# Graph-attention scores: five stages, attention vectors in four column groups, and the softmax halves spread over four last turns

### What does this kernel compute?

```python
h = jnp.maximum(_layernorm(x, axis=-1), 0.0)
...
def _L1_gnn_ref(H, W_lin, W_val, a, W_out, A0, src, dst):
    Xq = (H @ W_lin.T).reshape(bt, n, h, dh)
    Xv = (H @ W_val.T).reshape(bt, n, h, dh)
    Qs = Xq[:, src]
    Kt = Xq[:, dst]
    e = jnp.einsum('behd,hd->beh', jax.nn.leaky_relu(Qs + Kt, LRELU_SLOPE), a)
    e = e + jnp.log(A0[src, dst] + EPS)[None, :, None]
    m = jax.ops.segment_max(e_t, src, num_segments=n)
    ex = jnp.exp(e_t - m[src])
    attn = ex / denom[src]
```

### Which lines change?

The scores of a pair are formed by four matmuls whose results go to rows 0, 32, 64 and 96 of one PSUM bank, with the attention vectors widened to 32 columns by zeros, in place of four matmuls that write 4 rows of four banks. ScalarE then copies them with one activation of 128 x 512 instead of two of 4 x 1024, and the store has four DMAs a pair instead of two. The bank is now that of the h transposes of lane 1, so that these wait for the copy, and the product for queries and values waits for the leaky relu rather than for the copied scores. `scores` has five stages instead of four: relu, transposes of h and their copies are done one turn after the statistics; queries, values and edge sums in the turn after that; the leaky relu and the scores in a fifth. The order of the steps on each engine is another one. The softmax halves are dealt out one a turn over the last four turns (shift 0, weigh 0, shift 1, shift 2), and then weigh 1, shift 3 in the first turn of `layers` and weigh 2, weigh 3 in its second.

```diff
     y = [t[:, 0:CH] for t in lane[:PAIR]]
-    sc = [t[0:HEADS, CH:3 * CH] for t in lane[:PAIR]]
+    sc = lane[0][:, CH:2 * CH]
+    rows = [(l, j, (2 * l + j) * Q32) for l in range(PAIR) for j in range(2)]
...
-                if name == "statistics":
+                if name == "add":
                     for l in range(PAIR):
                         v.wait_ge(S["yT"], mark(k, l))
                         xs = x[:, bass.ds(of_pair(k, l), CH)]
                         link.mark(nc.vector.tensor_tensor(xs, xs, first[l][:, 0, :], ALU.add))
+                if name == "statistics":
                     link.sync()
                     v.sem_inc(T["passed_v"], 1)
                     norm_statistics(nc, link, N, x, k).then_inc(S["var"], 1)
                 if name == "scale":
+                    if not (isinstance(k, int) and k == 0):
+                        v.wait_ge(S["h"], mark(k - 1, PAIR - 1))
...
-                if name == "weigh" and isinstance(k, int) and k > PAIRS - 3:
-                    softmax_weigh(nc, v, link, T, M, k - (PAIRS - 2))
-                if name == "shift" and isinstance(k, int) and PAIRS - 4 < k < PAIRS - 1:
-                    softmax_shift(nc, v, link, T, M, k - (PAIRS - 3))
-            piped(v, 4, [(3, "z"), (3, "weigh"), (1, "statistics"), (1, "scale"), (2, "qv"), (3, "shift"), (0, "y")], run, link, PAIR + NORM_STATISTICS + NORM_SCALE + PAIR)
+                if name == "softmax" and isinstance(k, int) and k >= PAIRS - 4:
+                    if k == PAIRS - 3:
+                        softmax_weigh(nc, v, link, T, M, 0)
+                    else:
+                        softmax_shift(nc, v, link, T, M, {PAIRS - 4: 0, PAIRS - 2: 1, PAIRS - 1: 2}[k])
+            piped(v, 5, [(4, "z"), (1, "add"), (3, "qv"), (1, "statistics"), (1, "scale"), (4, "softmax"), (0, "y")], run, link, PAIR + NORM_STATISTICS + NORM_SCALE + PAIR)
...
-                    if name == f"s {l}":
-                        if l == 0:
-                            a.wait_ge(S["stored"], k * (16 * PAIR))
-                        a.wait_ge(S["s"], mark(k, l))
-                        nc.scalar.activation(sc[l][:, :], second[l][0:HEADS, :, :].rearrange("p k c -> p (k c)"), ACT.Copy).then_inc(S["sk"], 1)
+                if name == "s":
+                    a.wait_ge(S["stored"], k * (16 * STREAMS))
+                    a.wait_ge(S["s"], k + 1)
+                    nc.scalar.activation(sc[:, :], first[PAIR - 1][:, 1, :], ACT.Copy).then_inc(S["sk"], 1)
...
-            piped(a, 4, [(2, "hT"), (3, "keep"), (3, "s 0"), (3, "s 1"), (1, "root"), (2, "qv 0"), (1, "h 0"), (2, "qv 1"), (1, "h 1"), (2, "z"),
-                         (3, "exp")], run)
+            piped(a, 5, [(2, "h 0"), (3, "qv 0"), (2, "h 1"), (3, "qv 1"), (4, "keep"), (4, "s"), (2, "hT"), (1, "root"), (3, "z"), (4, "exp")], run)
...
                     if name == "yT":
+                        if l == 0 and not (isinstance(k, int) and k == 0):
+                            p.wait_ge(S["var"], k)
                         p.wait_ge(S["y"], mark(k, l))
...
                     if name == "hT":
                         p.wait_ge(S["h"], mark(k, l))
+                        if l == PAIR - 1 and not (isinstance(k, int) and k < 2):
+                            p.wait_ge(S["sk"], k - 1)
...
                         p.wait_ge(S["hTk"], mark(k, l))
                         if not (isinstance(k, int) and k == 0):
-                            p.wait_ge(S["sk"], mark(k - 1, l))
+                            p.wait_ge(S["leak"], mark(k - 1, l))
...
-                    if name == "s":
-                        p.wait_ge(S["leak"], mark(k, l))
-                        for j in range(2):
-                            last = nc.tensor.matmul(second[l][0:HEADS, j, :], T["ahead"][:, :], zl[l][:, j * CH:(j + 1) * CH], start=True, stop=True)
-                        last.then_inc(S["s"], 1)
+                if name == "s":
+                    p.wait_ge(S["leak"], mark(k, PAIR - 1))
+                    for l, j, row in rows:
+                        last = nc.tensor.matmul(first[PAIR - 1][row:row + Q32, 1, :], T["ahead"][:, :], zl[l][:, j * CH:(j + 1) * CH], start=True, stop=True)
+                    last.then_inc(S["s"], 1)
...
-            piped(p, 4, [(1, "yT"), (2, "hT"), (3, "s"), (2, "qv"), (2, "z"), (3, "flip")], run)
+            piped(p, 5, [(1, "yT"), (3, "qv"), (4, "s"), (2, "hT"), (3, "z"), (4, "flip")], run)
...
-                for l in range(PAIR):
-                    sp.wait_ge(S["sk"], mark(k, l))
-                    sp.dma_start(scratch[bass.ds(k * (PAIR * GB) + l * GB, GB), :, :].rearrange("b h e -> h b e"),
-                                 sc[l][:, :].rearrange("h (b e) -> h b e", b=GB)).then_inc(S["stored"], 16)
+                sp.wait_ge(S["sk"], k + 1)
+                for l, j, row in rows:
+                    sp.dma_start(scratch[bass.ds(k * (PAIR * GB) + l * GB + j * (GB // 2), GB // 2), :, :].rearrange("b h e -> h b e"),
+                                 sc[row:row + HEADS, :].rearrange("h (b e) -> h b e", b=GB // 2)).then_inc(S["stored"], 16)
...
                 if name == "softmax" and isinstance(k, int) and k < 2:
-                    for g in (2, 3):
-                        (softmax_weigh if k else softmax_shift)(nc, v, link, T, M, g)
+                    if k:
+                        softmax_weigh(nc, v, link, T, M, 2)
+                        softmax_weigh(nc, v, link, T, M, 3)
+                    else:
+                        softmax_weigh(nc, v, link, T, M, 1)
+                        softmax_shift(nc, v, link, T, M, 3)
...
                 if name == "exp" and isinstance(k, int) and k == 0:
-                    for g in (2, 3):
-                        softmax_exp(nc, a, M, g)
+                    softmax_exp(nc, a, M, 3)
```

More of the change, by code:

```diff
@@ L48 @@
 LTURNS = P // (LB * LLANES)
+Q32 = 32
+STREAMS = 2 * PAIR
 NB = P // LB
@@ L1271, in run @@
                         nc.scalar.activation(zl[l][:, :], second[l][:, :, :].rearrange("p k c -> p (k c)"), ACT.Copy).then_inc(S["zk"], 1)
-                    if name == f"s {l}":
-                        if l == 0:
-                            a.wait_ge(S["stored"], k * (16 * PAIR))
-                        a.wait_ge(S["s"], mark(k, l))
-                        nc.scalar.activation(sc[l][:, :], second[l][0:HEADS, :, :].rearrange("p k c -> p (k c)"), ACT.Copy).then_inc(S["sk"], 1)
+                if name == "s":
+                    a.wait_ge(S["stored"], k * (16 * STREAMS))
+                    a.wait_ge(S["s"], k + 1)
+                    nc.scalar.activation(sc[:, :], first[PAIR - 1][:, 1, :], ACT.Copy).then_inc(S["sk"], 1)
                 if name == "keep" and isinstance(k, int) and k == PAIRS - 1:
                     softmax_keep(nc, a, T, M, first[0][:, 0, :], 0)
-                if name == "exp" and isinstance(k, int) and PAIRS - 4 < k < PAIRS - 1:
-                    softmax_exp(nc, a, M, k - (PAIRS - 3))
-            piped(a, 4, [(2, "hT"), (3, "keep"), (3, "s 0"), (3, "s 1"), (1, "root"), (2, "qv 0"), (1, "h 0"), (2, "qv 1"), (1, "h 1"), (2, "z"),
-                         (3, "exp")], run)
+                if name == "exp" and isinstance(k, int) and k >= PAIRS - 4 and k != PAIRS - 3:
+                    softmax_exp(nc, a, M, {PAIRS - 4: 0, PAIRS - 2: 1, PAIRS - 1: 2}[k])
+            piped(a, 5, [(2, "h 0"), (3, "qv 0"), (2, "h 1"), (3, "qv 1"), (4, "keep"), (4, "s"), (2, "hT"), (1, "root"), (3, "z"), (4, "exp")], run)
         @block.tensor
@@ L1391, in softmax_shift @@
         v.wait_ge(M["shifted"], g)
-        v.wait_ge(M["weighted"], min(g, 2))
+        v.wait_ge(M["weighted"], max(g - 1, 1))
     link(nc.vector.tensor_tensor(s, s, T["logw"][:, :], ALU.add))
@@ L1403, in softmax_weigh @@
     if g:
+        v.wait_ge(M["shifted"], min(g + 2, GROUPS))
         v.wait_ge(M["weighted"], g)
@@ L1432, in softmax_load @@
 def softmax_load(sp, M, scratch, g, n, loaded):
-    sp.wait_ge(M["stored"], 16 * PAIR * (g + n) * (PAIRS // GROUPS))
+    sp.wait_ge(M["stored"], 16 * STREAMS * (g + n) * (PAIRS // GROUPS))
     rows = scratch[g * (P // GROUPS):(g + n) * (P // GROUPS), :, :]
@@ L1507, in run @@
                         if isinstance(k, int):
-                            v.wait_ge(M["stored"], 16 * PAIR * PAIRS)
+                            v.wait_ge(M["stored"], 16 * STREAMS * PAIRS)
                         else:
@@ L2014, in build @@
             ("st1", [P, 2, 3 * TURNS * LANES], F32), ("st2", [P, 1, 3 * TURNS * LANES], F32), ("bn1", [P, 2, 2], F32), ("bn2", [P, 2, 1], F32),
-            ("Wqv", [P, 2 * P], F32), ("ahead", [P, HEADS], F32), ("L1_Wout", [P, P], F32),
+            ("Wqv", [P, 2 * P], F32), ("ahead", [P, Q32], F32), ("L1_Wout", [P, P], F32),
             ("L2_W1", [P, P], F32), ("L2_b1", [P, 1], F32), ("L2_W2", [P, P], F32), ("L2_b2r", [P, 1, P], F32),
@@ L2106, in layout @@
     src, dst = np.asarray(a["L1_gnn_src"]), np.asarray(a["L1_gnn_dst"])
```

(2 more changed lines are left out.)

### Where does the old version spend its time?

One profiled execution on the slowest core, in us unless ns is written; L12 is line 12 of the kernel. 1 busy time (PEld: TensorE's weight loads), 2 busy tenths in 40 slices (PEclk: granted clock), 3 DMA queues, 4 the chain that ended last, 5 costly groups with the idle time before them and its releaser, 6 DMA issues. The chain is left out here.

```text
span 2120.8 us, 36004 instructions
## 1 busy us (share of the span) xinstructions
PE 1788.9 (84%) x9123; PEld 1401.7 (66%) x9135; DVE 1662.3 (78%) x6975; ACT 1218.7 (57%) x2962; POOL 121.9 (6%) x343
## 2 busy tenths in 40 slices
PE   3688899988857873699979999996898889889884
PEld 2576677766633331466657888885788778878874
DVE  5899999999998987777786666664787887787773
ACT  1155555555536764477745666665666666666662
POOL 0001110111000000100011211200000000000000
PEclk7555555555559997799999999998899999999996
DMA  4200000000000000000001112111001110110111
GB/s 109 72 1 0 0 0 0 0 0 0 0 1 1 1 1 1 1 3 8 5 4 21 20 29 60 20 29 26 35 10 32 41 18 24 40 41 6 36 21 21
DMA packets 48381, 39.02 MB, mean 18 GB/s; under 512 B 6365, under 2 KB 41886, under 8 KB 48030
## 3 DMA queue, kind: packets, MB, share of 16 engines
q1 hardware_dynamic: 48286, 37.89, 8.5%
HBM read 20.57 MB, written 17.30 MB: 18 GB/s over the span
## 5 line engine op out<-in xcount | busy, mean ns | idle before, releaser
L1837 ACT ACTIVATE x<-ls_gates,ls_lbias 128x256 f32<-128x256 f32 (+2 forms) x624 | 304.5, 564 | 71.3 <-PE ls_gates L1799 44.6
L1766 PE MATMUL ls_gates<-ls_Xhi,ls_Wih_hi 128*128 128x256 f32 (+2 forms) x624 | 212.0, 352 | 55.4 <-DVE ls_Xhi L1936 45.4
L1766 PE MATMUL ls_gates<-ls_Xhi,ls_Wih_lo 128*128 128x256 f32 (+2 forms) x624 | 207.6, 345 | 0.0
L644 ACT ACTIVATE eig_mu<-eig_pS,tiny 128x1 f32<-128x1 f32 x126 | 32.9, 261 | 243.2 <-PE eig_pS L711 243.2
L1766 PEld LDWEIGHTS ls_gates<-ls_Xhi,ls_Wih_hi 128*128 128x128 f32 x624 | 126.9, 203 | 68.6 <-DVE ls_Xhi L1936 49.8
L1883 ACT ACTIVATE x<-x 128x512 f32<-128x512 f32 (+2 forms) x144 | 70.2, 488 | 127.6 <-DVEq L1922 127.6
L1766 PE MATMUL ls_gates<-ls_Xlo,ls_Wih_hi 128*128 128x256 f32 (+2 forms) x624 | 141.2, 345 | 2.3 <-DVE ls_Xlo L1941 2.0
L718 PE MATMUL eig_pP<-IAQ,eig_u 128*128 128x128 f32 x252 | 97.1, 486 | 43.7 <-DVE eig_u L495 41.8
L1559 ACT ACTIVATE g_lane<-g_B 128x512 f32<-128x512 f32 x128 | 76.4, 597 | 98.6 <-PE g_B L1641 44.1
L1766 PEld LDWEIGHTS ls_gates<-ls_Xhi,ls_Wih_lo 128*128 128x128 f32 x624 | 127.0, 204 | 8.0
L718 PEld LDWEIGHTS eig_pP<-IAQ,eig_u 128*128 128x128 f32 x252 | 61.0, 301 | 101.0 <-DVE eig_u L495 101.0
(11 more groups left out here) (491 smaller groups left out, 4903.6 us busy)
## 6 DMA issues: line engine op xcount, KB each, us to landing
rest<-x SPq DMA_DIRECT2D x128, 64.0 KB, 2.4
x<-rest SPq DMA_DIRECT2D x8, 1024.0 KB, 4.9
out<-x SPq DMA_DIRECT2D x256, 32.0 KB
x<-in_Wih SPq DMA_DIRECT2D x1, 1024.0 KB, 4.8
x<-in_Whh SPq DMA_DIRECT2D x1, 1024.0 KB, 6.6
scratch<-g_lane SPq DMA_DIRECT2D x32, 16.0 KB
L_W<-in_L_W SPq DMA_DIRECT2D x2, 128.0 KB
g_sm_s<-scratch SPq DMA_DIRECT2D x1, 256.0 KB, 2.6
```

The lines of the kernel that those rows point to most:

```text
L1766: return nc.tensor.matmul(G[l][:, q, 0:n].rearrange("p (w b) -> p w b", b=LB), Wx[w][:, w0 + q * P:w0 + (q + 1) * P], view(X(i, l, part), ...
L1837: return nc.scalar.activation(g[l][GATE[q]][:, 0:n], G[l][:, GATE[q], 0:n], ACT.Tanh if q == "g" else ACT.Sigmoid, bias=bias[:, (skip - 1) ...
```

### How long did it take before?

| what | value |
|---|---|
| median of 3 runs | 2124.47 us (2123.39 to 2129.48) |
| the profiled execution, its own time | 2122.59 us |
| its span | 2120.8 us |
| TensorE busy over the span | 1788.9 us (84%) |
| VectorE busy | 1662.3 us (78%) |
| ScalarE busy | 1218.7 us (57%) |
| the steps y of `scores` (VectorE, 32 of them) | started from 862.6 to 1045.8 us |

### What was expected?

TensorE, busy 24.80 of 25.00 us, was taken to set the pace in the scores stage; 2124.5 - 20 (turns) + 5 (drain) = 2109.5 us, so 2110 us predicted, 2092 to 2129 in 8 of 10 cases.

### Did it help?

The kernel now needs 0.67% less time.

| kernel | median us | lowest to highest | ratio to the kernel before (95% interval) |
|---|---|---|---|
| before | 2124.74 (4 runs) | 2123.39 to 2129.48 | 1 |
| changed | 2112.05 (4 runs) | 2110.45 to 2113.07 | 0.9933 (0.992 to 0.9947) |

The change makes the kernel 12.7 us faster; 2110 us was predicted. The profiled execution of the changed kernel took 2113.07 us and its span is 2111.3 us, 9.5 us less than the span of before.

A forecast was written before the change was run, and what follows sets the result against it.

The forecast's parts named there:

- the turns: Scores stage: one turn falls by 1.3 us, from 12.72 to about 11.4; over some 15 turns 20 us less.
- the drain: End of the scores stage: a fifth stage adds a short serial turn, leaks 2.36 and last scores 2.2, together about 5 us.
- all four groups abreast: Scores on TensorE: if all four column groups ran fully abreast, the VectorE chain would stop the gain near 2095 us.
- the four products of the scores run side by side in four column groups: Scores on TensorE: products in different groups overlap, cutting eight instructions of 0.44 us each to 2.2 us in all.
- groups that do not overlap: Scores on TensorE, strongest opposing case: eight steps stay, fifth stage and new waits come on top, 2133 us; slower 0.13.
- the staircase: Scores on TensorE: a product's two instructions follow each other, issue order kept; five steps rather than eight, 2.2 us.
- TensorE sets the pace: Scores stage: TensorE is busy 24.80 of 25.00 us at a granted clock of 1.00 and bounds the stage.
- over 6 us of slack in 25: Scores stage: VectorE, busy 18.56 us, and ScalarE, busy 19.06, have room and should follow a shorter turn.
- a chain through VectorE: One scores turn: leak, products, h transposes, root, scale, y is nearly as long as the shortened turn of about 11.4 us.
- the moved softmax halves: Softmax around the end of scores and start of layers: halves are moved, not removed, so counted as zero.

### Why was the prediction right?

The time of the changed kernel, 2112.05 us, lies 2 us from the 2110 us predicted. The cause and the direction were right; that the number came so near was in part luck. Of the steps three were wrong in size and one in kind, and they offset each other: the turns gave more than forecast (24.7 us, not 20), and the drain and the layers took more back (6.9 and 3.8 us, not 5 and 0). The prediction had a separate figure for the case that came about, all four groups abreast: near 2095 us. That was 17 us too low.

- **The main cause, as predicted: the four products of the scores run side by side in four column groups.** The eight instructions of a pair took TensorE 3.53 us before and 0.99 us after, at a granted clock of 1.00 in both, and the turn fell from 12.72 to 10.80 us. With all of the change but the column groups (the same five stages, the products at full width one after the other) the kernel took 2145.75 us, 33.7 us above the changed kernel and 21.5 us above the one before; there the scores took 3.43 us and the turn 12.85 us. For this case, groups that do not overlap, the prediction had priced 2133 us; it was 13 us more, and the drain alone, the time after the last step y, had grown by 17.5 us. So neither the single copy on ScalarE nor the new order explains the gain. The Trainium skill, page "TensorE: Matmul & The Clock Gate", section "Part 3: Packing small matmuls — row/col tiling", gives 2.38 times for three column tiles of 32 with 512 columns. It has no figure for four of them; here they give 3.53 / 0.99 = 3.6 times, and the trace shows four matmuls that start within 0.04 us.

- **Wrong in size: the staircase.** The prediction took the two instructions of one product to follow each other and the order of issue to be kept, so that each product starts one step after the one before it: five steps of 0.44 us, 2.2 us. The trace shows two steps: four matmuls start within 0.04 us at 964.09, the other four behind them, 0.99 us in all. So the scores gave back 2.54 us a turn and not 1.3 us; 0.6 us of it went into new waits, the turn fell by 1.92 us, and from the first to the last transposes of y 24.7 us were saved and not 20.

- **Wrong in kind: that TensorE sets the pace, and that VectorE and ScalarE, with "over 6 us of slack in 25", "should follow".** ScalarE's idle time was 5.94 us of the 25, not over 6 us; above all, the two had idle time, but no slack. With the column groups alone put into the four stages of before the kernel took 2124.28 us, ratio 1.0 (0.999 to 1.0009): TensorE's scores were 1.26 us a turn shorter, it waited 1.40 us for VectorE's copies instead, and the turn stayed at 12.73 us. A loop of ScalarE's copies of z, the leaks, add, statistics, root, scale and the two relus took exactly one turn. The prediction had put down the fifth stage as a cost alone. In the changed kernel the relus are done a turn later than the statistics that they need, and the loop is gone; whether the new order of steps would have opened it within four stages was not tried, as stages and order were never parted. The gain needs the groups and this arrangement, and either alone is worth nothing or less (2124.28 us for the groups alone and 2145.75 us for the rest of the change without them, against 2124.26 us).

- **What stops the turn at 10.80 us: a loop through VectorE, as feared, but sooner.** The prediction said that with the groups fully abreast a chain through VectorE would limit the gain, at about 2095 us, and named the h transposes as a link of it. The loop does not go by them. In the changed kernel VectorE waits 0.71 us a turn for TensorE's second product of queries and values and then runs through statistics, root, scale and y to the next leak, for which TensorE waits 0.25 us before its next products of queries and values. With y moved into that wait and nothing else changed, the kernel took 2104.08 us, and the turn was 10.3 to 10.7 us.

- **The drain, somewhat too small.** The fifth stage was to lengthen the drain by 5 us. From the last transposes of y to the layers' first matmul it was 32.1 us before and 39.0 us after, 6.9 us more. The last leaks and scores stand alone as forecast (TensorE waits 2.15 us for them); on top, a softmax half in the turn after the last y delays the leaks, and TensorE waits 2.81 us.

- **Wrong in size: the moved softmax halves, put at zero.** The layers became 3.8 us longer (404.3 to 408.1 us). With the halves in the old order and all else of the change kept they took 404.3 us again, the scores stage grew by only 0.5 us, and the kernel took 2107.55 us, 4.5 us less than the changed kernel. Over six kernels, three with the new order had layers of 405.8 to 408.1 us and three with the old one 404.3 to 404.4 us. In the new order the longer half, weigh 1, stands in the layers' first turn in place of shift 2, which makes that turn of VectorE 1.9 us longer. The rest goes with TensorE's clock: over 10 us, of the second turn's products, the granted clock was 0.60 where it is 0.83 in the kernel before and with the old order, and the product with S took 4.74 us from start to start where it took 3.89 us before. Why the clock was lower was not isolated.

The terms as measured are -24.7 + 6.9 + 3.8 = -14.0 us, against -20 + 5 = -15 us forecast and -12.7 us between the medians. What is left, 1.3 us, is less than the 3.9 us by which the recurrent part, the same code in every kernel, differs between single profiles; why it differs was not looked into.

### What carries over to other kernels?

An idle share is not slack: before pricing what TensorE gives back, follow the loop of the other engines through one turn, from a step back to itself, and see whether it has a gap anywhere. If it has none, the freed time is worth nothing until that loop is opened too, here with a deeper pipeline and a new order of steps, and the two should be tried as a pair, since each alone may show nothing or a loss. Thin stationary operands (4 of 128 columns here) are a good place for column groups, and a step that waits for nobody belongs where its engine waits, not at the turn's end.

### What did the runs show of the hardware that was not expected?

- Four products of 512 columns of f32, each two instructions, in four column groups: 0.99 us instead of 3.53 us, with all eight weight loads done in 0.16 us. Going from full-width weights to the groups and back, once each a turn, cost little: the products of queries and values took 3.66 us until the scores began, against 3.56 us where the scores were full-width products too, and the 0.99 us are 0.13 us over two steps of 0.43 us. That puts it at about 0.2 us a turn, an estimate from these two traces.
- Full-width products with nearly all weights zero took 3.43 us for eight instructions, as the ones with four columns did (3.53 us). Here the width of the weights did not matter, only whether the products ran side by side.
- A VectorE scan over 256 elements took 0.69 us in most places and 1.53 us at 1067.96 in the changed kernel, in the layers' first turn, where GpSimd was busy too (4.26 us of the first 10). In the kernel before a scan in the same place took 1.69 us (at 1087.38), so this is not the change's doing. Whether GpSimd is the cause was not tried.
